# The second convolution of a GNN block by seven products at points of a polynomial

**Trace summary.** The page is one execution under the profiler, slowest core; times in us unless marked ns, Lnnn a source line. Parts: engine busy times, 40 slices in busy tenths (PEclk is TensorE's granted clock), DMA queues, the critical chain, the costliest instruction groups (busy, mean ns, idle before and its releaser), DMA issues.

```text
span 312.4 us, 5842 instructions
## 1 busy us (share of the span) xinstructions
PE 294.6 (94%) x2030; PEld 268.2 (86%) x2030; DVE 257.0 (82%) x621; ACT 179.8 (58%) x330; POOL 25.9 (8%) x36
## 2 busy tenths in 40 slices
PE   6978679899899999999999999999999999999985
PEld 6877668699898999889998999899988999899864
DVE  6699997998999898978897789969897888755362
ACT  1676493799339851895449751994269554530340
POOL 7200300400002000200020000200020000100000
PEclk9999999999999999999999999999999999999996
DMA  6990049276057303930095106730292001001101
GB/s 187 254 206 4 1 123 218 66 150 121 2 132 168 106 3 86 192 111 17 2 216 132 58 3 136 165 105 2 52 213 74 0 21 49 3 0 39 31 13 54
DMA packets 28320, 27.45 MB, mean 88 GB/s; under 512 B 2532, under 2 KB 19956, under 8 KB 28164
## 3 DMA queue, kind: packets, MB, share of 16 engines
q1 hardware_dynamic: 27272, 26.62, 36.7%
q0 software_dynamic: 160, 0.07, 0.5%
q10 hardware_dynamic: 860, 0.40, 0.4%
HBM read 22.88 MB, written 4.19 MB: 87 GB/s over the span
## 4 chain that ended last, share of the span: by engine, by line
PE 79%; issue 8%; DVE 5%; DMA 3%; ACT 2%; SPq 1%; POOL 1%; DVEq 0%; POOLq 0%
PE bank L1131 21%; PE bank L1133 21%; PE bank L1132 21%; PE bank L1243 4%; PE bank L1212 3%; PE bank L1186 2%; PE bank L1301 2%; SPq L278 1%; DMA place<-in_x 1%; DMA edge_m<-in_L_gnn_conv_w 1%; PE bank L1233 1%; PE bank L1353 1%; ACT x_norm L410 1%; POOL rstd L349 1%; PE bank L1310 1%
## 5 line engine op out<-in xcount | busy, mean ns | idle before, releaser
L1131 PE MATMUL bank<-a_hi,w_hi 128*128 128x248 f32 (+2 forms) x328 | 93.8, 286 | 6.2 <-DVE w_lo L872 3.6
L1133 PE MATMUL bank<-a_hi,w_lo 128*128 128x248 f32 (+2 forms) x328 | 91.1, 278 | 0.0
L1132 PE MATMUL bank<-a_lo,w_hi 128*128 128x248 f32 (+2 forms) x328 | 91.0, 278 | 0.0
L1131 PEld LDWEIGHTS bank<-a_hi,w_hi 128*128 128x128 f32 x328 | 61.9, 189 | 8.0 <-issue 5.2
L1132 PEld LDWEIGHTS bank<-a_lo,w_hi 128*128 128x128 f32 x328 | 62.0, 189 | 0.6
L1133 PEld LDWEIGHTS bank<-a_hi,w_lo 128*128 128x128 f32 x328 | 61.8, 188 | 0.0
L349 POOL TENSOR_TENSOR rstd<-var_eps,halves 128x8 f32<-128x8 f32 (+1 forms) x9 | 14.1, 1569 | 199.9 <-DVE var_eps L681 199.9
L1131 PE MATMUL bank<-h_hi,w_hi 128*128 128x512 f32 x64 | 27.2, 425 | 0.7 <-ACT h_hi L437 0.6
L485 ACT ACTIVATE nmp_hi<-bank 128x512 fp32r<-128x512 f32 x16 | 9.5, 592 | 28.7 <-PE bank L1243 28.7
L1132 PE MATMUL bank<-h_lo,w_hi 128*128 128x512 f32 x64 | 25.4, 396 | 0.0
L1133 PE MATMUL bank<-h_hi,w_lo 128*128 128x512 f32 x64 | 25.3, 396 | 0.0
(11 more groups left out here) (157 smaller groups left out, 662.0 us busy)
## 6 DMA issues: line engine op xcount, KB each, us to landing
adj_in<-in_adj SPq DMA_DIRECT2D x64, 256.0 KB, 6.2
place<-in_x SPq DMA_DIRECT2D x32, 64.0 KB, 2.4
out<-x_slot SPq DMA_DIRECT2D x32, 64.0 KB
out<-place SPq DMA_DIRECT2D x30, 64.0 KB
x_slot<-in_x SPq DMA_DIRECT2D x28, 64.0 KB, 2.3
place<-in_L_gnn_conv_w SPq DMA_DIRECT2D x1, 1088.0 KB, 7.7
place<-in_L_gnn_w_ih SPq DMA_DIRECT2D x1, 384.0 KB, 5.9
x_slot<-in_x ACTq DMA_DIRECT2D x4, 64.0 KB, 2.3
```

What stands on the lines that cost most here:

```text
L1131: pe.matmul(out, w_hi[:, mat, :], hi, start=start, stop=False)
L1132: pe.matmul(out, w_hi[:, mat, :], lo, start=False, stop=False)
L1133: final = pe.matmul(out, w_lo[:, mat, :], hi, start=False, stop=stop)
```

**Timings so far.**

- median of 3 runs: 313.8 us (313.05, 313.8, 315.37)
- profiled execution, span (its own time is not listed apart): 312.4 us
- TensorE matmul busy: 294.6 us, 94%
- VectorE busy: 257.0 us, 82%
- ScalarE busy: 179.8 us, 58%
- GpSimd busy: 25.9 us, 8%
- mean granted TensorE clock: 0.992
- chain that ended last: PE 79%, issue 8%, DVE 5%, DMA 3%

**Computes.**

```python
h = maximum(layernorm(x), 0)                  # input of the block, and residual xc inside it
a = relu(bn1(conv1d(xc, conv1_w, pad=0)))     # 1 tap
c = bn2(conv1d(a, conv2_w, pad=8))            # 17 taps, 128 -> 128 channels
x_conv = relu(c + xc)
A = exp(-dist(h @ w_se.T + b_se)) * adj
x_nmp = A @ relu(h @ w_msg.T + b_msg)
out = x + gru(concat(x_conv, x_nmp), h)       # gates r, z, n
```

**Change tried.** The four phases are taken as the coefficients of a polynomial. It is evaluated at seven points (`H` a half with the sign turned, `P1` and `M1` at plus and minus one, `P2` and `M2` at plus and minus two, `ZERO` and `INF` the first and the last coefficient), each point has one product with five shifts (35 in all), and the output phases are put together from the seven products with constants scaled by the second normalization. The weights at the points are formed from the taps before they are transposed, on VectorE and GpSimd. The points of the activations are evaluated on VectorE, the far ones (`P2`, `M2`) of the first pair on GpSimd. ScalarE scales the first product of each plus/minus couple out of PSUM. The padding of the activations by zero blocks goes. The order of the calls changes on all engines.

```diff
...
+        POINTS = ("H", "P1", "M1", "P2", "M2", "ZERO", "INF")
+        SHIFTS = (-2, -1, 0, 1, 2)
+        U_AT = {name: i for i, name in enumerate(POINTS[:5])}
+        PHASE = 5
+        OPERAND = {**U_AT, "ZERO": 5, "INF": 6}
+        SUM_AT, QUAD_AT, QUARTER_AT = 9, 11, 13
...
+            def taps_at_two():
+                pool.wait_ge(tap_t, 1)
+                pool.wait_ge(tap_ends, 3)
+                pool.wait_ge(tap_pad, 2)
+                pool.wait_ge(near_ready, 3)
+                pool.wait_ge(far_ready, 2)
+                pool.tensor_tensor(p_nat, t_next2[:, :, 1:3, :], t_here[:, :, 1:3, :], ALU.subtract).then_inc(tap_p, 1)
+                pool.wait_ge(tap_p, 1)
+                pool.tensor_scalar(p_nat[:, :, 0, :], p_nat[:, :, 0, :], 2.0, None, ALU.mult).then_inc(tap_p, 1)
+                pool.wait_ge(tap_p, 2)
+                pool.wait_ge(wT_done, splits_until("H1"))
+                pool.tensor_tensor(plus_two, p_nat[:, :, 1, :], p_nat[:, :, 0, :], ALU.add).then_inc(tap_two, 1)
+                pool.wait_ge(tap_two, 1)
+                pool.tensor_tensor(minus_two, p_nat[:, :, 1, :], p_nat[:, :, 0, :], ALU.subtract).then_inc(tap_two, 1)
+
+            def taps_at_ends():
+                pool.wait_ge(tap_q, 3)
+                for e in range(2):
+                    pool.tensor_tensor(ends_nat[:, 5 * e:5 * e + 5, :], q_nat[:, :, 2 + e, :], q_nat[:, :, e, :],
+                                       ALU.subtract).then_inc(tap_far, 1)
+
+            pool.wait_ge(a1f_ready, 2)
+            far_points(0, 0)
+            taps_at_two()
+            taps_at_ends()
+            norm_rstd(2, slice(0, PB))
...
+            def a1_high(t, part):
+                wait(act, product_done["INF"], t)
+                if part == "near":
+                    act.wait_ge(near_ready, 3 * (t + 1))
+                elif part == "far":
+                    act.wait_ge(far_ready, 2 * (t + 1))
+                else:
+                    act.wait_ge(a1f_ready, 2 * t + 2)
+                to, src = A1_PARTS[part]
+                act.activation(a1_hi[:, to], a1_f[:, src], ACT.Copy).then_inc(a1hi_ready[part], 1)
 
...
+            def first_out(s, e):
+
+                act.wait_ge(product_done[("M1", "M2")[e]], s + 1)
+                act.wait_ge(coef_ready, 1)
+                wait(act, sum_ready[e], 2 * s)
+                act.activation(two_of(first_of[e][:, :]), slot(("P1", "P2")[e]), ACT.Identity,
+                               bias=(bn_shift[:, 1:2], zero_col[:, :])[e], scale=coef(("P1", "P2")[e])
+                               ).then_inc(first_ready[e], 1)
 
...
+            def near_points(t):
                 dve.wait_ge(a1f_ready, 2 * t + 2)
-                wait(dve, a1hi_ready, 2 * t)
-                wait(dve, a1lo_ready, 2 * t)
-                here, back, ahead = blocks(0, VN), blocks(-1, VN), blocks(0, VN + 1)
-                dve.tensor_tensor(a1_f[:, S0, :, here], a1_f[:, 1, :, here], a1_f[:, 2, :, here], ALU.add
-                                  ).then_inc(sums_ready, 1)
-                dve.tensor_tensor(a1_f[:, S1, :, back], a1_f[:, 3, :, back], a1_f[:, 0, :, ahead], ALU.add
-                                  ).then_inc(sums_ready, 1)
-                dve.tensor_tensor(a1_f[:, C0:C1 + 1, :, back], a1_f[:, 2:4, :, back], a1_f[:, 0:2, :, ahead], ALU.add
-                                  ).then_inc(sums_ready, 1)
-                dve.wait_ge(sums_ready, 4 * t + 2)
-                dve.tensor_tensor(a1_f[:, CS, :, back], a1_f[:, S0, :, back], a1_f[:, S1, :, back], ALU.add
-                                  ).then_inc(sums_ready, 1)
-
-            def a1_low_sums(t):
-                dve.wait_ge(a1hi_ready, 2 * t + 1)
-                dve.tensor_tensor(a1_lo[:, 4:9, :, blocks(-1, VN)], a1_f[:, 4:9, :, blocks(-1, VN)],
-                                  a1_hi[:, 4:9, :, blocks(-1, VN)].bitcast(F32), ALU.subtract).then_inc(a1lo_ready, 1)
-
-            def a1_low_phases(t):
-                dve.wait_ge(a1hi_ready, 2 * t + 2)
-                dve.tensor_tensor(a1_lo[:, 0:4, :, blocks(0, VN)], a1_f[:, 0:4, :, blocks(0, VN)],
-                                  a1_hi[:, 0:4, :, blocks(0, VN)].bitcast(F32), ALU.subtract).then_inc(a1lo_ready, 1)
+                wait(dve, a1lo_ready["near"], t)
+                x01, x23 = a1_f[:, PHASE:PHASE + 2], a1_f[:, PHASE + 2:PHASE + 4]
+                sums, quarters = (a1_f[:, at:at + 2] for at in (SUM_AT, QUARTER_AT))
+                dve.tensor_tensor(sums, x01, x23, ALU.add).then_inc(near_tmp, 1)
+                dve.scalar_tensor_tensor(quarters, x23, 0.25, x01, ALU.mult, ALU.add).then_inc(near_tmp, 1)
+                dve.wait_ge(near_tmp, 2 * t + 1)
+                dve.tensor_tensor(a1_f[:, U_AT["P1"]], sums[:, 0], sums[:, 1], ALU.add).then_inc(near_ready, 1)
+                dve.tensor_tensor(a1_f[:, U_AT["M1"]], sums[:, 0], sums[:, 1], ALU.subtract).then_inc(near_ready, 1)
+                dve.wait_ge(near_tmp, 2 * t + 2)
+                dve.scalar_tensor_tensor(a1_f[:, U_AT["H"]], quarters[:, 1], -0.5, quarters[:, 0], ALU.mult, ALU.add
+                                         ).then_inc(near_ready, 1)
+
+            def far_points(t):
+                dve.wait_ge(a1lo_ready["far"], t)
+                x01, x23 = a1_f[:, PHASE:PHASE + 2], a1_f[:, PHASE + 2:PHASE + 4]
+                quads = a1_f[:, QUAD_AT:QUAD_AT + 2]
+                dve.scalar_tensor_tensor(quads, x23, 4.0, x01, ALU.mult, ALU.add).then_inc(quads_ready, 1)
+                dve.wait_ge(quads_ready, t)
+                for name, factor in (("P2", 2.0), ("M2", -2.0)):
+                    dve.scalar_tensor_tensor(a1_f[:, U_AT[name]], quads[:, 1], factor, quads[:, 0], ALU.mult, ALU.add
+                                             ).then_inc(far_ready, 1)
+
+            def a1_low(t, part):
+                dve.wait_ge(a1hi_ready[part], t + 1)
+                to, src = A1_PARTS[part]
+                dve.tensor_tensor(a1_lo[:, to], a1_f[:, src], a1_hi[:, to].bitcast(F32), ALU.subtract
+                                  ).then_inc(a1lo_ready[part], 1)
 
...
+            def conv_begun(s):
+
+                dve.wait_ge(product_done["H"], s + 1)
+                dve.wait_ge(hf_ready, 2 * s + 2)
                 wait(dve, convlo_ready, 2 * s)
                 wait(dve, convhi_ready, 2 * s)
-                to = conv_f[:, half(k)].rearrange("p (q e w) -> p e q w", q=2, e=2)[:, e]
-                product, rest = (ap.rearrange("p (q k w) -> p k q w", q=2, k=2)[:, k]
-                                 for ap in (bank[B_CB][:, :], pre[e]))
-                dve.scalar_tensor_tensor(to, product, bn_scale[:, 1:2], rest, ALU.mult, ALU.add
-                                         ).then_inc(convf_ready, 1)
+                if s == 0:
+                    dve.wait_ge(coef_ready, 1)
+                    dve.wait_ge(tap_t, 1)
+                    dve.wait_ge(tap_ends, 3)
+                hs = h_f[s % 2][:, :].rearrange("p (k r w) -> p r k w", k=2, r=4)
+                for r in range(4):
+                    dve.scalar_tensor_tensor(conv_phase(r), slot("H"), coef(f"H{r}"), hs[:, r], ALU.mult, ALU.add
+                                             ).then_inc(z_begun, 1)
+
+            def diff_and_sum(s, e):
+
+                minus = ("M1", "M2")[e]
+                dve.wait_ge(product_done[minus], s + 1)
+                dve.wait_ge(first_ready[e], s + 1)
+                wait(dve, (z_one, z_two)[e], (2, 4)[e] * s)
+                for i, name in enumerate((minus + "_neg", minus)):
+                    dve.scalar_tensor_tensor(two_of(diff_sum[e][:, i * VC:(i + 1) * VC]), slot(minus), coef(name),
+                                             two_of(first_of[e][:, :]), ALU.mult, ALU.add).then_inc(sum_ready[e], 1)
+
+            def conv_one(s):
+                dve.wait_ge(z_begun, 4 * (s + 1))
+                dve.wait_ge(sum_ready[0], 2 * (s + 1))
+                added = diff_sum[0].rearrange("p (e k w) -> p e k w", e=2, k=2)
+                for r in (0, 2):
+                    to = conv_f.rearrange("p (k r w) -> p r k w", k=2, r=4)[:, r:r + 2]
+                    dve.tensor_tensor(to, to, added, ALU.add).then_inc(z_one, 1)
+
+            def conv_two(s):
+                dve.wait_ge(z_one, 2 * (s + 1))
+                dve.wait_ge(sum_ready[1], 2 * (s + 1))
+                for r, (factor, i) in enumerate(((8.0, 0), (4.0, 1), (2.0, 0), (1.0, 1))):
+                    dve.scalar_tensor_tensor(conv_phase(r), two_of(diff_sum[1][:, i * VC:(i + 1) * VC]), factor,
+                                             conv_phase(r), ALU.mult, ALU.add).then_inc(z_two, 1)
+
+            def conv_end(s, name):
+                dve.wait_ge(product_done["INF"], s + 1)
+                dve.wait_ge(z_two, 4 * (s + 1))
+                to = conv_phase({"ZERO": 3, "INF": 0}[name])
+                dve.scalar_tensor_tensor(to, slot(name), coef(name), to, ALU.mult, ALU.add).then_inc(convf_ready, 1)
 
...
```

(178 more changed lines are left out.)

511 lines of the change are left out of this document (232 added, 279 removed).

**Outcome.** The edit cost 11.1% of the run time.

The kernel takes 348.49 us (347.46 to 349.9 in 4 runs) against 314.18 us (313.05 to 315.37) for the kernel before: a ratio of 1.111, with a 95% interval of 1.106 to 1.116. The profiled execution took 347.46 us, its span is 345.7 us, and its mean granted clock 0.946 (0.992 before).

The account below looks back on a forecast made before the run. VectorE, needing 33.2 us a pair against TensorE's 32.3, was taken as the bound, with stalls from its order; to the 314.18 us before, 6 us for six pairs, plus 2 first, minus 2 last, gave 320 us, range 308 to 330.

Parts of the forecast that it names:

- six steady pairs: Steady pairs after the first: each about 35.3 us, one more than before, over six pairs 6 us.
- the first pair: First pair: more transposes and a longer preparation of weights in series lose perhaps 2 us.
- the last one: Last pair, where VectorE has slack: a gain of 2 us.
- The direction: Whole kernel: slower, with a chance of 0.67 for slower by over 1%.
- the mechanism in the steady pairs: Steady pairs: TensorE stalls 2 to 4 us a pair behind VectorE's order, with work ahead of the n gate's argument.
- VectorE's added work: Each pair: 15 operations become 27, about 10.2 us become 14.4, so VectorE needs 29 + 4.2 = 33.2 us.
- TensorE's saving: Each pair: 18 fewer matmuls save TensorE about 2 us, so it would need 32.3 us.
- The strongest way to the other side: Most pairs: VectorE's gaps fill, 33.2 us or less, kernel about 303 us; faster by over 1% had chance 0.18.

**Why the prediction was wrong.**

**The measured outcome and its main cause.** The kernel became 11.1% slower (348.5 against 314.2 us), and 28.3 of the 33.3 us between the two spans are lost in the first pair, before the steady work begins. The main cause is that there VectorE forms the weights at the seven points ahead of the products, and that its queue and ScalarE's hold back other results that TensorE needs: with both of these changed (and the n gate's argument moved, which acts on later pairs), the first pair was 18.9 us shorter. Three things were shown one by one. (1) The weights at the seven points are formed ahead of the first products on VectorE and GpSimd. With that left out, the kernel took 335.4 us, 13.1 us less; 7.6 of the 13.1 are gone when GpSimd's part alone is left out, because the two engines hold each other up: a 1280-column operation of VectorE took 4.19 us beside GpSimd and 1.49 us without. (2) The order of the first pair puts low weights behind the next pair's statistics, the distance sides behind a scaling, and h's low part behind the last sums: with the order alone changed the kernel took 339.7 us, 8.8 us less. (3) With these waits TensorE's granted clock was 0.76 on average from 25.6 to 71.4 us, a mix of its two levels; with dummy matmuls in most of the waits, and all else as it was, it was 1.00 there and the kernel took 343.7 us, 4.8 us less. The third overlaps the first two: with those two changed the clock of the first pair was 0.93 instead of 0.86.

**The step that failed.** The prediction added 6 us for six steady pairs, 2 us for the first pair and took off 2 us for the last one. The term that failed is the first pair's: with more transposes and a longer preparation of weights in series it "loses perhaps 2 us". No row stood behind it, and it measured 28.3 us. Counting by the rows of before would have helped little: the weights at the points take 8 operations with 6,912 columns on VectorE, about 8.4 us at 0.17 us an operation and 1.02 ns a column (an estimate), and the copies and differences that go take about 7.8 us. Those 8 operations took 16.4 us, and 10.6 us when GpSimd's part was left out. The count lacks what no row of before showed: long operations of VectorE and GpSimd side by side, and taps read 68 bytes apart. VectorE's work in the first pair grew from 60.3 to 75.7 us, and 6.8 us of that growth were gone without GpSimd's part. Two signs were there, though. VectorE was already busy for 60.3 of the first 68.4 us, so that work added to it could hardly fit into the stretch. And the new order of the first pair could be read in the change; the prediction looked for waits behind other work in the steady pairs alone, found the right one there, and did not look in the first pair, where the order cost 8.8 us.

**The direction and the steady pairs.** The direction was right, and so was the mechanism in the steady pairs. The prediction had TensorE stall because statistics and low parts stand ahead of the n gate's argument, and a pair one us longer. The trace has just that wait, 1.7 or 1.8 us in each of five pairs, and moving the argument ahead of the low parts took 7.7 us off the kernel. Those pairs lost 1.6 us each on average, not 1.0, and unevenly: three lost 0.5 to 1.1 us, two lost 2.7 and 3.0. In these two the granted clock is 0.96 and 0.95, in the others 1.00: it fell to the lower of its two levels after the wait. The timeline of PE after shows it by two couples of starts, right behind the wait and after the clock has risen again:

```profile
131.13 0.63 PE L1201 MATMUL bank<-nmp_lo,w_hi 128*128 128x512 f32 x1
131.56 0.63 PE L1202 MATMUL bank<-nmp_hi,w_lo 128*128 128x512 f32 x1
...
134.71 0.39 PE L1201 MATMUL bank<-conv_lo,w_hi 128*128 128x512 f32 x1
134.94 0.40 PE L1202 MATMUL bank<-conv_hi,w_lo 128*128 128x512 f32 x1
```

The starts lie 0.43 and 0.23 us apart. Why a wait of the same length was followed by the lower level in two pairs and not in the other three, no run shows. Five pairs lost 8.0 us where six were given 6; the sixth lost nothing (41.9 us before and after, to the output transposes of the last pair).

**VectorE's added work.** It was put at 4.2 us a pair, which would have kept VectorE busy for 33.2 us of it, and measured 2.6 us (163.5 against 150.4 us over five pairs). The durations were right (418, 479 and 688 ns against 426, 478 and 686 ns). But an operation that follows another at once starts before that one's record ends, as the timeline of DVE after shows in a steady pair:

```profile
191.69 0.43 DVE L764 TENSOR_TENSOR a_f<-a_f 128x256 f32<-128x256 f32 x1
192.03 0.43 DVE L765 TENSOR_TENSOR a_f<-a_f 128x256 f32<-128x256 f32 x1
```

Two operations of 0.43 us start 0.34 us apart. With 1.02 ns a column, that leaves some 0.08 us as the fixed part of an operation in a dense row, not 0.17 (an estimate), so the twelve more operations cost about 1 us where 2 were charged. That brings 4.2 us down to about 3.2; the other 0.6 stays open.

**TensorE's saving.** It was put at 2 us a pair, which nearly fits: of a pair of 34.8 us TensorE waited 1.7 us for the argument and 0.5 us for the distance sides, which leaves 32.6 us against a forecast of 32.3. The last pair, where VectorE has slack, was given a gain of 2 us; its part behind the output transposes fell from 29.6 to 26.6 us.

**The strongest way to the other side** was that VectorE's gaps fill and pairs take 33.2 us. This did not happen: even with the wait for the argument gone, pairs took 34.2 to 34.9 us, with VectorE busy for about 32.1 of them, and with TensorE still waiting 0.6 to 0.9 us for the low part of the convolution and 0.5 us for the distance sides. That VectorE's amount of work bounds these pairs now, and not its order, was not shown: no run took work off VectorE in them. With the first pair's order, the forming of its weights and the argument all changed or left out, the kernel came to 321.0 us, still 1.9% above the kernel before. That this lies close to the 320 us of the forecast is chance: it is a kernel that leaves out work.

**What stays open.** With those three edits the first pair is still 9.4 us longer than before: 6.2 us more without a matmul and 3.2 us more of matmuls, at a granted clock of 0.93. No run took it apart. The transposes of weights, 35 instead of 17, are one candidate that every run kept. Whether the seven products pay in a kernel with the weights formed elsewhere was not tried.

**What to carry to other kernels.**

When products are traded for evaluations on another engine, follow the first, unrepeated round as closely as the steady one: there the weights are formed, too, and an engine that is already busy for nine tenths of it is likely to turn what is added into time. Work given to GpSimd to relieve VectorE did not relieve it here: where both read SBUF side by side, each waited for the other. A wait of TensorE cost its length here and, in two pairs of five and in most of the first pair, slower matmuls behind it, so of two orders with equal work try the one whose waits are short or filled.

**Hardware behaviour that was not expected.**

- VectorE and GpSimd block each other for whole operations. The 256-column sum took 1.48 us beside GpSimd and 0.41 us without, the 1280-column one 4.19 and 1.49 us; an operation of four columns on GpSimd took 3.38 us while VectorE ran a long one. Low weights, with one of two inputs in PSUM, took no longer beside GpSimd (0.88 and 0.87 us for two). The page "SBUF — State Buffer" of the Trainium skill (section "Who interferes with whom") says that a VectorE instruction with two SBUF inputs and a GpSimd instruction that reads SBUF exclude each other, and the second one waits until the first ends; the starts and ends in this trace agree to 0.1 or 0.2 us.
- Operations that read the taps 68 bytes apart were slower by more than half: 512 columns took 1.07 us against 0.69 us with columns side by side, and 2,048 columns 3.79 us with GpSimd all but idle. Between the two sizes that is about 1.77 ns a column, against 1.02 for columns side by side. That the distance is the reason is inferred from what sets these operations apart; no run changed it alone. The page "SBUF — State Buffer" of the Trainium skill (section "Door 1: The DMA port swizzle", in its remark on cachelines) says that each access that goes on to a new line of 16 bytes pays a penalty; the slower operations agree, and the page gives no figure for this engine there.
- VectorE's records overlap: 256-column operations of 0.43 us started 0.34 us apart.
- A wait of 1.8 us was followed by matmuls at the lower clock in two of five pairs, 0.43 instead of 0.23 us from start to start.
